# A reordered prologue with fewer key stores, split projections and extra products of ones

### What does this kernel compute?

```python
q, k, v = x @ Wq.T, x @ Wk.T, x @ Wv.T
qh = q.reshape(b, s, 4, 8, 8)
kh, vh = k.reshape(b, s, 8, 8), v.reshape(b, s, 8, 8)
scores = jnp.einsum('bsqhd,bthd->bqhst', qh, kh) / np.sqrt(8)
a_dot = jnp.einsum('bqhst,bthd->bsqhd', softmax(scores), vh)
sigma_q = elu(q.reshape(b, s, 4, 64))
a_mem = sigma_q @ memory / (sigma_q @ memory_norm)
w = sigmoid(memory_weight)
x = layernorm(x + a_dot * (1 - w) + a_mem * w)
...
wu, wg, wd = ternary(W_up), ternary(W_gate), ternary(W_down)
x = layernorm(x + (silu(x @ wu.T) * (x @ wg.T)) @ wd.T)
```

### Which lines change?

- The pieces of the keys are stored in one issue for the high and one for the low piece of a chunk, each with a source that repeats the piece for its three copies and each as soon as that piece is there, where three issues per chunk stored both pieces together.
- The first query piece is projected, split and stored ahead of the key pieces of the second chunk or of the operand loads; the projections of the queries of the second chunk come behind the first early products.
- Projections of the second and third chunk are split into their two halves of the contraction, with an early product between the halves; the memory reads are spread among the early products; the last chunk's memory read has no early products between.
- The DMA of the feed-forward weights (ScalarE's queue) waits for the first query operand; the first sum of weights comes earlier.
- `move_max` of the first quad stands ahead of the third query load on SP's queue; it stood behind the fourth chunk's first query store.
- The elu results of chunks 1 and 3 get buffers of their own (in the memory of `tneg`), and the PSUM banks are dealt out anew.
- PE multiplies ones with ones into free banks at three places (`keep_running`: 10, 8 and 5 products of 128 x 128 in float32) where it waits.
- The lists of GpSimd and VectorE follow the new order: on VectorE `elu(0)`, the first maxima and the first chunk's memory scaling come ahead of `take_rest(1, 0)`, and the last eight early maxima are all ahead of `scale_mem(3, ...)`.

```diff
@@ -57,8 +57,8 @@
-PROJ = ((0, 2), (1, 2), (0, 0), (0, 1), (1, 0), (1, 1), (0, V), (1, V),
-        (2, 2), (2, 0), (2, 1), (2, V), (3, 2), (3, V), (3, 0), (3, 1))
+PROJ = ((0, 2), (0, 0), (1, 2), (0, 1), (0, V), (1, V), (1, 0), (1, 1),
+        (2, 2), (2, V), (2, 0), (2, 1), (3, 2), (3, V), (3, 0), (3, 1))
...
@@ -113,7 +113,10 @@
-        sig = [sb(f"sig{j}", [P, HALF]) for j in range(2)]
+        tneg = sb("tneg", [P, ER * DM], BF16)
+        sig_even = [sb(f"sig{j}", [P, HALF]) for j in range(2)]
+        sig_odd = [tneg[:, :].bitcast(F32)[:, HALF * j:HALF * (j + 1)] for j in range(2)]
+        sig = (sig_even, sig_odd)
...
@@ -148,7 +150,7 @@
-        BOUND_BANKS = (6, 0)
+        BOUND_BANKS, FSUM_BANK = (6, 4), 7
...
@@ -161,15 +163,15 @@
-            return (2, 4, 4, 4)[ch] + kc
+            return ((2, 3), (4, 5), (7, 4), (7, 4))[ch][kc]
-            return ((7, 4, 0, 2), (5, 6, 1, 3), (6, 7, 5, 4), (6, 7, 5, 4))[ch][j]
+            return ((7, 4, 0, 2), (5, 6, 1, 3), (5, 6, 7, 4), (5, 6, 7, 4))[ch][j]
-            return ((7, 4), (5, 6), (6, 7), (4, 5))[ch][st % 2]
+            return ((7, 4), (5, 6), (7, 4), (5, 6))[ch][st % 2]
...
@@ -323,16 +325,17 @@
             def load_kop(b, hs):
-                sp.wait_ge(pk_out[hs], 16 * PIECES * (b + 1))
+                sp.wait_ge(pk_out[hs], 32 * (b + 1))
                 sp.wait_ge(ops_set, 4 * (b + 1))
                 sp.dma_start(kop[rows_of(hs, MAX_ROW), b, :, :].rearrange("r h s -> r (h s)"),
                              kd[b, hs].rearrange("r a (d h) s -> (r a d) (h s)", d=DH)).then_inc(kop_in[b], 16)
             def store_keys(ch):
-                sp.wait_ge(rest_done, split_nth(ch, 2))
-                for a in range(PIECES):
-                    sp.dma_start(kd[ch // 2, ch % 2, :, a].rearrange("r f s -> f r s"), pck[:, ch % 2, :, :]).then_inc(pk_out[ch % 2], 16)
+                for r, done in enumerate((hi_done, rest_done)):
+                    sp.wait_ge(done, split_nth(ch, 2))
+                    src = pck[:, ch % 2, r, :].unsqueeze(1).broadcast_to([DKV, PIECES, HALF])
+                    sp.dma_start(kd[ch // 2, ch % 2, r].rearrange("a f s -> f a s"), src).then_inc(pk_out[ch % 2], 16)
             def store_queries(ch, j, n):
...
@@ -343,9 +346,9 @@
             store_keys(0)
             store_keys(1)
+            store_queries(0, 0, 0)
             load_kop(0, 0)
             load_kop(0, 1)
-            store_queries(0, 0, 0)
             sp.wait_ge(pc_out[0][0], 16 * KPIECES)
             load_qop(0, 0)
             store_queries(0, 0, 1)
...
@@ -354,9 +357,10 @@
                 for n in range(2):
                     store_queries(ch, j, n)
             store_keys(2)
+            load_kop(1, 0)
             for n in range(2):
                 store_queries(2, 0, n)
-            load_kop(1, 0)
+            move_max(0, 0)
             sp.wait_ge(pc_out[0][0], 2 * STORED)
             load_qop(0, 2)
             for n in range(2):
...
@@ -366,8 +370,6 @@
             for j in range(2):
                 for n in range(2):
                     store_queries(3, j, n)
-                if j == 0:
-                    move_max(0, 0)
             for j in range(2):
                 for n in range(2):
                     sp.wait_ge(pc_out[j][n], 2 * STORED)
...
@@ -572,41 +584,42 @@
             copy_x(0)
             copy_x(1)
             high(0, 2)
+            high(0, 0)
             high(1, 2)
-            high(0, 0)
+            middle(0, 0)
             high(0, 1)
-            middle(0, 0)
             middle(0, 1)
             act.wait_ge(mw_in, 16)
             nc.scalar.activation(w1[:, 1:2], w1[:, 0:1], ACT.Exp, scale=-1.0).then_inc(w_step, 1)
-            high(1, 0)
             elu_exp(0)
-            high(1, 1)
-            middle(1, 0)
-            middle(1, 1)
             copy_v(0)
             copy_v(1)
-            elu_exp(1)
+            act.wait_ge(qop_in[0], 32)
             for w in range(3):
                 act.dma_start(raw_as(w, first_raw(w)), f_dram[w]).then_inc(f_in[w], 16)
+            high(1, 0)
+            middle(1, 0)
+            high(1, 1)
+            middle(1, 1)
+            elu_exp(1)
             copy_x(2)
             high(2, 2)
+            copy_v(2)
             high(2, 0)
+            sum_weight(0)
             high(2, 1)
             middle(2, 0)
+            copy_x(3)
             middle(2, 1)
-            copy_v(2)
             elu_exp(2)
-            copy_x(3)
             high(3, 2)
+            sum_weight(1)
             copy_v(3)
-            sum_weight(0)
             high(3, 0)
+            middle(3, 0)
             high(3, 1)
-            middle(3, 0)
             middle(3, 1)
             elu_exp(3)
-            sum_weight(1)
             sum_weight(2)
             def high_pieces(g):
...
@@ -1051,50 +1074,60 @@
                 if st == 0:
                     pe.wait_ge(w_step, 5)
                     pe.wait_ge(sig_done, 2 * ch + 2)
-                if ch == 3 and st == 0:
-                    pe.wait_ge(rest_done, split_nth(ch, 2))
-                    pe.wait_ge(v_done, ch + 1)
+                if (ch, st) == (2, 0):
+                    pe.wait_ge(rest_done, split_nth(3, 2))
+                if (ch, st) == (2, 1):
+                    pe.wait_ge(v_done, 4)
                 if st >= 2:
                     pe.wait_ge(mem_scaled, n - 1)
                 for f in range(2):
-                    last = pe.matmul(ps[:, mem_bank(ch, st), 130 * f:130 * (f + 1)], sig[f][:, P * st:P * (st + 1)],
+                    last = pe.matmul(ps[:, mem_bank(ch, st), 130 * f:130 * (f + 1)], sig[ch % 2][f][:, P * st:P * (st + 1)],
                                      memd[:, :], start=True, stop=True)
                 last.then_inc(mem_ready, 1)
             def turn_x(ch, kc):
                 pe.wait_ge(x_in[ch], 16)
-                if ch == 2:
-                    pe.wait_ge(mem_scaled, TPC * ch)
-                if ch == 3:
+                if (ch, kc) == (2, 0):
+                    pe.wait_ge(mem_scaled, TPC)
+                if (ch, kc) == (2, 1):
+                    pe.wait_ge(scale_step, 6)
+                if (ch, kc) == (3, 0):
                     pe.wait_ge(rest_done, split_nth(2, 2))
+                if (ch, kc) == (3, 1):
                     pe.wait_ge(v_done, 3)
                 for st in range(TPC):
                     last = pe.transpose(ps[:, x_bank(ch, kc), P * st:P * (st + 1)], xr[:, TPC * ch + st, P * kc:P * (kc + 1)], identf[:, :])
                 last.then_inc(xt_ready, 1)
+            def keep_running(bank, n):
+
+                for _ in range(n):
+                    pe.matmul(ps[:, bank, 0:P], ones[:, :], ones[:, :], start=True, stop=True)
+
             def turn_bound(b):
                 pe.wait_ge(spread_ready, 2 * (b + 1))
                 if b:
-                    pe.wait_ge(rest_done, split_nth(0, 2))
+                    pe.wait_ge(mem_scaled, TPC)
                 for k in range(2):
                     last = pe.transpose(ps[:, BOUND_BANKS[b], P * k:P * (k + 1)], spread[:, k, :], identf[:, :])
                 last.then_inc(top_ready, 1)
-            def project(ch, j):
+            def project(ch, j, kcs=range(KC)):
                 np_ = P if j < 2 else DKV
                 pe.wait_ge(xt_copied, KC * (ch + 1))
-                if ch < 2 and j == 2:
-                    pe.wait_ge(wt_copied, 2 * KC)
                 if (ch, j) == (1, 1):
                     pe.wait_ge(scale_step, 1)
+                if ch == 2 and j < 2:
+                    pe.wait_ge(mem_scaled, 2 * TPC)
                 if ch == 3 and j < 2:
-                    pe.wait_ge(mem_scaled, TPC * ch)
-                for kc in range(KC):
+                    pe.wait_ge(sig_done, 2 * (ch - 1) + j + 1)
+                for kc in kcs:
                     last = pe.matmul(ps[0:np_, proj_bank(ch, j), :], WT[:, kc, P * j:P * j + np_], xT[:, kc, ch % 2, :],
                                      start=(kc == 0), stop=(kc == KC - 1))
-                last.then_inc(proj_ready, 1)
+                    if kc == KC - 1:
+                        last.then_inc(proj_ready, 1)
             def project_v(ch):
...
@@ -1301,64 +1334,98 @@
                         last.then_inc(down_ready, 1)
+            def early(*ks):
+
+                for k in ks:
+                    early_scores(k)
+
+            def project_half(ch, j, kc):
+
+                project(ch, j, (kc,))
+
             for ch in range(2):
                 for kc in range(KC):
                     turn_x(ch, kc)
             project(0, 2)
             turn_bound(0)
+            project(0, 0)
             project(1, 2)
-            for ch in range(2):
-                for j in range(2):
-                    project(ch, j)
+            project(0, 1)
             project_v(0)
             project_v(1)
+            pe.wait_ge(rest_done, split_nth(1, 2))
+            pe.wait_ge(const_ready, CONSTS)
+            keep_running(0, 10)
+            early(0)
```

(199 more changed lines are left out.)

### What does the profiler show before the change?

How to read it: one execution, slowest core, us unless ns; L and a number is a source line. 1 busy time by engine, 2 the same in 40 slices (tenths; PEclk the granted TensorE clock), 3 DMA queues, 4 the chain that set the end, 5 groups by cost and what they waited for, 6 DMA issues and landing times. The chain is left out here.

```text
span 797.5 us, 18204 instructions
## 1 busy us (share of the span) xinstructions
PE 751.7 (94%) x7116; PEld 249.3 (31%) x7116; DVE 717.5 (90%) x878; ACT 646.8 (81%) x1189; POOL 151.2 (19%) x222
## 2 busy tenths in 40 slices
PE   7786899999999999999999999999999999999996
PEld 4533322222222222222222222222222223335554
DVE  4957899999999999999999999999999998677556
ACT  4334599999999999999999999999999998874442
POOL 5413152636100000000000000000000001234444
PEclk9779599999999999999999999999999999999998
DMA  5875302020000001000000000000000000000001
GB/s 154 273 199 126 88 23 76 22 76 23 23 23 23 22 23 38 26 23 22 23 23 22 23 23 23 23 23 23 23 23 22 23 3 2 2 1 1 28 28 53
DMA packets 22165, 33.84 MB, mean 42 GB/s; under 512 B 5760, under 2 KB 17920, under 8 KB 21504
## 3 DMA queue, kind: packets, MB, share of 16 engines
q1 hardware_dynamic: 21104, 27.44, 12.9%
q10 hardware_dynamic: 976, 5.24, 1.8%
HBM read 21.92 MB, written 9.96 MB: 40 GB/s over the span
## 5 line engine op out<-in xcount | busy, mean ns | idle before, releaser
L783 DVE TENSOR_REDUCE mx<-ps 128x1 f32<-128x1024 f32 x512 | 586.9, 1216 | 14.3 <-PE ps L1120 13.9
L654 ACT ACTIVATE prob<-ps 128x512 f32<-128x512 f32 x1024 | 556.4, 597 | 48.6 <-PE ps L1154 35.8
L1168 PE MATMUL ps<-prob,vop 128*32 128x256 f32 x4096 | 327.6, 392 | 9.9 <-ACT acc_sb L643 9.9
L1154 PE MATMUL ps<-qop,kop 51*128 51x512 bf16 x1024 | 310.3, 385 | 1.6 <-DVE attn L810 0.8
L1120 PE MATMUL ps<-kop,qop 48*128 48x512 f16 x1024 | 304.5, 390 | 4.9 <-DMA qop<-q_pieces 2.2
L1168 PEld LDWEIGHTS ps<-prob,vop 128*32 128x32 f32 x4096 | 81.1, 108 | 216.7 <-issue 108.4
L1154 PEld LDWEIGHTS ps<-qop,kop 51*128 51x128 f16 x1024 | 60.5, 94 | 213.9 <-ACT prob L654 180.9
L436 POOL TENSOR_TENSOR mpc<-mx,zeros 128x16 bf16<-128x16 f32 x32 | 7.2, 224 | 498.3 <-DVE mx L783 498.3
L1282 PE MATMUL ps<-qop,upT 128*128 128x512 f16 x256 | 59.5, 380 | 5.5 <-DVE rest L916 5.4
L1120 PEld LDWEIGHTS ps<-kop,qop 48*128 48x128 bf16 x1024 | 53.2, 94 | 15.6 <-issue 9.9
L478 POOL TENSOR_TENSOR prob<-rest,prob 128x512 f16<-128x512 f32 x24 | 28.1, 1181 | 35.4 <-ACT prob L626 35.4
(11 more groups left out here) (117 smaller groups left out, 426.2 us busy)
## 6 DMA issues: line engine op xcount, KB each, us to landing
qop<-q_pieces SPq DMA_DIRECT2D x64, 192.0 KB, 3.2
q_pieces<-pcs SPq DMA_DIRECT2D x16, 192.0 KB, 4.7
q_pieces<-upT SPq DMA_DIRECT2D x16, 192.0 KB, 3.4
xr<-in_L_attn_x SPq DMA_DIRECT2D x4, 512.0 KB, 5.7
k_pieces<-pck SPq DMA_DIRECT2D x12, 128.0 KB, 2.4
kop<-k_pieces SPq DMA_DIRECT2D x4, 384.0 KB, 4.9
out<-kop SPq DMA_DIRECT2D x3, 512.0 KB, 2.9
fraw<-in_L_ffn_W_up ACTq DMA_DIRECT2D x1, 1024.0 KB, 7.2
```

Source lines behind the costliest of these rows:

```text
L654: nc.scalar.activation(prob[:, t % PSLOTS, :], ps[:, 4 + slot_of(t) % 3, :], ACT.Exp, scale=SCALE).then_inc(prob_done, 1)
L783: v.tensor_reduce(mx[:, c % 2, p:p + 1], ps[:, 2 * (p % 2):2 * (p % 2) + 2, :], AX.XY, ALU.max, negate=True).then_inc(max_done, 1)
L1154: pe.matmul(ps[:, 4 + slot_of(t) % 3, :], kop[rows, b, HG * hg + j, key:key + P], qop[rows, c, j, :], start=True, stop=True).then_inc(scor ...
L1168: last = pe.matmul(ps[VW * j:VW * (j + 1), ACC, cols], vop[:, b, key_tile(t), HG * hg + j, :], prob[:, t % PSLOTS, cols], start=(group == ...
```

### How long did it take before?

| | before |
|---|---|
| device time, median of 3 | 800.16 us |
| the profiled execution's own time | 799.39 us |
| its span in the profile | 797.5 us |
| PE busy | 751.7 us (94%) |
| VectorE busy | 717.5 us (90%) |
| ScalarE busy | 646.8 us (81%) |
| GpSimd busy | 151.2 us (19%) |

### What was predicted before the run?

Bound: a chain through all engines in the prologue, its early maxima waiting for query operands through DRAM. Terms -5, -6, about -2 and +3 us sum to -10 us: 790 us, 8 times in 10 between 784 and 797.

### What happened to the run time?

Slower: a run takes 0.78% more time than it did.

The changed kernel took 807.57 us (median of six executions, 798.94 to 809.79) against 800.26 us before (six, 799.25 to 802.97): the ratio is 1.0078, with a 95% interval from 1.0055 to 1.0100. It is slower, where about 10 us less were forecast. Its executions fall into two groups: the traced one took 798.94 us at a mean granted clock of 0.985, the other five 806.58 to 809.79 us at 0.975 to 0.977, so the first trace does not show the loss that the median has.

What follows compares the result with a forecast made beforehand.

Steps and rivals of the forecast that it cites:

- about 10 us less: Whole kernel: the forecast sum of -10 us, to 790 us; faster given 0.83.
- The work of the second chunk that moves behind the first early products, the ones and the last memory read: Prologue: moved second-chunk work, products of ones and a last memory read without maxima between its steps cost +3 us.
- VectorE's work as nearly the same: Prologue and first quad: VectorE has nearly the same work after the change; some 17 of 59 us idle, recoverable at most.
- The first early product at about 26 us: Prologue: fewer key issues and an earlier first query piece bring this product from 31.3 to about 26 us, -5 us.
- PE kept near full clock by split projections and ones, a third of VectorE's idle time closed: Early products: spread split projections and products of ones close about a third of VectorE's idle time, -6 us.
- The first quad at full clock: First quad: PE, busy 9.40 of 9.5 us at half clock, gives back about 2 us at full clock.
- The way to slower: Prologue: ScalarE's wait or the third query load delays later chunks and the clock falls; near 803 us, slower 0.09.
- The gains: Prologue and first quad: earlier first early product -5 us, VectorE's idle time -6 us, first quad about 2 us.

### Why was the prediction wrong?

The main cause of the outcome is work that the change took out of a wait. Before, PE projected the second chunk's queries and read the first chunk's memory ahead of the first early product (the first product that needs the first query load), while the first queries were split and on their way through DRAM; the change does this after the load, between the early products, and lets PE multiply ones in the wait instead. With that work put back in place of the first ten products of ones, on PE and on the engines that follow it, the kernel took 796.97 us instead of 807.57, and the first attention product, which ends the prologue, started at 85.77 us instead of 91.24 (both in traced executions, of 795.83 and 798.94 us).

Point by point:

- **The work of the second chunk that moves behind the first early products, the ones and the last memory read, forecast at +3 us together.** This is the step that made the change a loss: the displaced work, with the wait that it leaves empty, is worth 10 us in the median, and about 8 us by the ratios to the kernel before (0.9976 with the work put back, 1.0071 to 1.0078 without). The changed kernel left PE idle for 5.72 us and VectorE for 5.86 us before the first early product, and from that product to the first attention product it then took 62.2 us (29.05 to 91.24) where 58.0 had been enough (31.28 to 89.26) and 55.7 were with the work put back (30.10 to 85.77). The forecast counted VectorE's work as nearly the same, which is true of the sum, but not of the stretch behind the load that sets the end: there VectorE had 47.35 us of work instead of 41.42, and 44.36 with the work put back.
- **The first early product at about 26 us, -5 us.** It came at 29.05 us. The load was issued 5.1 us earlier as forecast, but 6.85 us instead of 3.94 passed from its issue to the product: it now follows the loads of the key operands by 1.2 us, and the 16 DMA engines are full from 20 to 31 us (share 1.03, against 0.80 before). The Trainium skill, "Trainium Kernel Development and Optimization", section Key Constraints, states that DMAs issued from the SP, ACT and POOL queues all run on the same 16 DMA engines and interleave; from 20 to 29 us this trace has transfers of SP's queue alone, so it shows the 16 engines full and not a mixing of queues. With only the stores and the order of the first query changed in the old kernel, the product came 1.8 us earlier and the time did not change: 799.58 us, ratio 0.9999 (0.9980 to 1.0018).
- **PE kept near full clock by split projections and ones, a third of VectorE's idle time closed, -6 us.** In the changed kernel's traced, quick execution (798.94 us) VectorE was idle 14.84 us between the first early and the first attention product, 16.56 us before: 1.7 us of the 6 came. The clock at the end of the prologue was high (1.00 from 80 to 99.5 us, 0.50 before), but most executions of the changed kernel ran at a mean of 0.975, hardly above the 0.971 of before. Without any ones it took 807.28 us. With 30 of them instead of 10 in the wait for the first query load it took 805.25 us, and one long execution of that kernel shows where the clock goes: in the middle of the prologue, from 55 to 65, 79 to 86 and other stretches, at 0.72 over 42 us, where a quick execution of the changed kernel has 0.96. That execution starts its first attention product 9.0 us later than the quick one.
- **The first quad at full clock, -2 us.** This fits the traced execution: its first attention product started 2.0 us later than before, and its span was 0.5 us shorter.
- **The way to slower: ScalarE waiting in order for the first query load, or the third query load held behind the row maxima, and a falling clock, near 803 us.** It named the direction and the clock, but its two queues were not the cause. ScalarE's 12.33 us ahead of the second chunk ended with PE's projection, 5.6 us after its weight DMAs had begun to be issued, so its own wait for the load had ended by then and the displaced projection held it. No engine stood still for the third query load.

The gains were mis-sized as well. They were forecast at 13 us together; with the displaced work put back the rest of the change gained 3.3 us in the median and 1.9 us by the ratio, 0.9976, whose interval (0.9950 to 1.0002) still takes in no gain at all.

How much of the 10 us is plain order and how much the clock can be read only in part. Between the changed kernel's quick execution and the one with the work put back the clock from the first early to the first attention product is nearly the same (0.86 and 0.85), so the 6.5 us by which these stretches differ are order; the executions differ by 3.1 us only, and with the work put back the clock from 90 to 99.5 us, in the first quad, was the lower one (0.69 against 1.00). At the lower clock the order of the change is the longer one too: at 0.75, in the long execution with 30 ones, the stretch took 69.65 us, where the kernel before took 57.98 at 0.74. The rest goes with the clock: 13 of the changed kernel's 16 executions took 804.98 us or more, and with the work put back seven of ten took 797.03 us or less. Filling the wait with 30 ones instead of 10 gained 1.5 to 2.3 us in the median and 3 to 4 us by the ratios, with intervals that overlap, so how the loss divides between the idle wait and the displaced work is not settled. Why the wait filled with work makes the mid-prologue drops rarer was not settled either; no trace caught a long execution of the changed kernel itself, only of its variant with 30 ones.

### What carries over to other kernels?

A wait for a round trip is where the work belongs that the path behind it does not have room for; before it is given to products that only keep the clock, look at what real work stands behind it, and count busy time over the stretch that sets the end, not over the stage. An earlier issue need not be as much earlier a landing when it joins a full DMA stage (here 5.1 us earlier became 2.2), so follow the load to its consumer. And set the traced execution's time beside the median and the mean clock of all executions: here the trace at first showed a kernel that nearly ties, while most executions were 8 us longer.

### What did the runs show of the hardware?

The clock took different ways from nearly the same point on. After a stretch much alike from 52 to 55 us, the granted clock from 55 to 65 us was 0.52 in one trace (1.2 GHz for nearly all of the ten microseconds) and 1.00 (2.4 GHz) in another of nearly the same program, with 10 products of ones in the first wait instead of 30; the two executions differ by 9.2 us. The Trainium skill, "TensorE: Matmul & The Clock Gate", section What's actually happening, describes a clock of two levels, 1.2 and 2.4 GHz, and the 0.52 and 1.00 agree with it. It also states that the point of a switch varies because the activity window behind it runs on freely and does not start with the kernel; no run here shows that window.

The clock can also fall while the profile shows PE fully busy. Windows of the changed kernel's first trace (length; busy PE, PEld, DVE, ACT, POOL; granted clock; DMA share, GB/s), and PE's timeline there:

```profile
72.00:74.00 2.00, 2.00 (x18) 1.78 (x18) 2.00 (x4) 1.05 (x3) 0.00 (x0) 0.98 0.70 140
74.00:76.00 2.00, 2.00 (x4) 0.84 (x3) 1.56 (x2) 0.25 (x1) 0.00 (x0) 0.50 0.58 165
```

```profile
67.81 1.93 PE L1127 MATMUL ps<-prob,WT 128*64 128x512 f32 x4 [1.95 <-ACT prob L537]
...
71.83 2.00 PE L1136 MATMUL ps<-WT,prob 128*128 128x64 f32 x16
```

Just before it fell, from 71.83 to 73.83 us, PE had done the value projection, in products of 64 columns, after a stretch with waits of up to 1.95 us. So a PE shown busy right before did not mean here that the clock would hold.
